# Cross-attention block on eight cores: four half chunks of the feed-forward part in two parts through the last seven attention slots

## The diff under test

Four half chunks, those of chunks 0 and 1, are made in two parts: five matmuls with the high part of the weights, and later three with its remainder. The high parts of the first two come in slot 73, ahead of the transposes of the last maxima; the other parts follow in slots 74 to 79. They go to the banks that the maxima used, as do all later chunks. After the last slot ScalarE takes two Gelus before it copies the last group's sums, and the turns, scalings, turns back and the projection of the last attention half come one to two chunks later among the chunks of the feed-forward part. The weight parts are loaded earlier, the last four of them in slots 53, 55, 56 and 57, and GpSimd copies parts 3, 4 and 5 in one go, ahead of the norm of that phase.

```diff
@@ -49,8 +49,10 @@
 ST, SM, OB, DB = 0, 3, 6, 7
 RING = 3
 TURN_BANKS = (SM, SM + 1, SM + 2, DB)
-ACC = (ST, OB)
-FB, FRING = 2, 4
+ACC = ((ST, ST + 1), (OB, ST + 2))
+FF_BANKS = (DB, SM, SM + 1, SM + 2)
+FRING = len(FF_BANKS)
+TAIL = ST + 2
 STORED = 2
 LAST = NG - 1
 Q_PARTS, K_PARTS = (0, 1, 0), (0, 0, 1)
@@ -59,13 +61,14 @@
 TILES = ["k2A", "k2B", "k2C", "qA", "kA", "qB", "kB", "qkC", "q0A", "q0B", "q0C", "q1A", "q1B", "q1C"]
 
 
-WA_LOAD_AT = ((1, 7), (1, 16), (2, 14), (2, 17), (3, 0), (3, 4))
+WA_LOAD_AT = ((1, 7), (1, 16), (2, 13), (2, 15), (2, 16), (2, 17))
 WEIGHTS_AT = (4, 9, 17)
 WA_LO_AT = (12, 13, 14)
 WB_LOAD_AT = (10, 19)
 
-FF_FIRST_AT = ((SLOTS - 3, 1), (SLOTS - 2, 1), (SLOTS - 1, 1))
-FF_FIRST_SIDES = ((0, 0), (0, 1), (1, 1))
+FF_HI_FIRST = (SLOTS - 7, 0)
+FF_FIRST_AT = {(SLOTS - 6, 1): (1, 0, "hi"), (SLOTS - 5, 1): (0, 1, "hi"), (SLOTS - 4, 1): (0, 0, "lo"),
+               (SLOTS - 3, 1): (0, 1, "lo"), (SLOTS - 2, 0): (1, 1, "lo"), (SLOTS - 1, 0): (1, 0, "lo")}
 
 PE_AT = {"turn 2": -5, "turn 3": -1, "by feature 1": 5, "turn 4": 5, "by feature 2": 7, "project 0": 13,
          "project 1": 13, "features 01": 19, "features 2": 20, "tile A": 21, "tile B": 21, "tile C": 21}
@@ -76,9 +79,9 @@
           "lo 2": 21, "tile A": 21, "tile B": 21, "tile C": 21}
 SP_AT = {"stack A": 11, "gather": 13, "spread": 19}
 
-FF_AT = {"turn": 0, "scale": 0, "by feature 1": 1, "round 1": 1, "split 1": 1, "round 0": 1, "by feature 2": 2,
-         "split 2": 2, "round 2": 3, "norm": 3, "wb hi 0": 4, "project": 4, "residual": 4, "wb hi 1": 6,
-         "wb lo 0": 6, "wb lo 1": 7, "features": 13}
+FF_AT = {"turn 2": 0, "turn 3": 0, "turn 4": 2, "scale 2": 1, "scale 3": 1, "scale 4": 2, "by feature 1": 3,
+         "round 1": 3, "split 1": 3, "round 0": 1, "by feature 2": 4, "split 2": 4, "round 2": 5, "wb hi 0": 4,
+         "project": 6, "residual": 6, "wb hi 1": 6, "wb lo 0": 6, "wb lo 1": 7, "norm": 7, "features": 13}
 
 PV_AT = {0: (10, 10, 14, 14), 1: (10, 10, 14, 14), 2: (10, 10, 14, 14), 3: (10, 10, 13, 13), 4: (9, 9, 11, 11)}
 MAXIMA_AT = 0
...
 
     def ff_bank(k, side):
 
-        return FB + (2 * k + (1 - side) + 1) % FRING
+        return FF_BANKS[(2 * k + (1 - side) + 1) % FRING]
 
     block = es.enter_context(nc.Block())
 
@@ -672,27 +671,42 @@
         smax(6, 0), smax(6, 1)
         pe.wait_ge(v_evac, 2 * NT)
 
-        def pair_of(r, f, sides=(1, 0)):
+        def chunk_todo(r, f, side):
+
+            cols, toks = slice(side * F + f * P, side * F + f * P + P), cols_of(r)
+            return products(part(wah, cols), part(wal, cols), part(h1, toks), part(h2, toks), DC)
+
+        with_wah, with_wal = (0, 1, 4, 6, 7), (2, 3, 5)
+
+        def first_chunk_hi(f, side):
+
+            pe.wait_ge(*lo_done(3, 1))
+            pe.wait_ge(*lo_done(3, 2))
+            pe.wait_ge(wa_hi, 2 * DC - 1 + side)
+            pe.wait_ge(*({3: (mt_evac, GROUPS), 4: (smax_used, 2 * SLOTS - 2), 5: (smax_used, 2 * SLOTS - 1),
+                          DB: (smax_used, 2 * SLOTS)}[ff_bank(f, side)]))
+            todo = chunk_todo(0, f, side)
+            for k in with_wah:
+                nc.tensor.matmul(ps[:, ff_bank(f, side), 0:HALF], *todo[k], start=(k == 0), stop=False)
+
+        def first_chunk_lo(f, side):
+
+            pe.wait_ge(wa_lo[0], 2 + (1 - side))
+            pe.wait_ge(wa_lo[1], 3 - (1 - side))
+            todo = chunk_todo(0, f, side)
+            for k in with_wal:
+                ins = nc.tensor.matmul(ps[:, ff_bank(f, side), 0:HALF], *todo[k], start=False, stop=(k == with_wal[-1]))
+            ins.then_inc(ag_ready, 1)
+
+        def pair_of(r, f):
 
             k = MC * r + f
-            toks = cols_of(r)
-            for side in sides:
+            for side in (1, 0):
                 if f == 0:
                     pe.wait_ge(*lo_done(3 + r, 1))
                     pe.wait_ge(*lo_done(3 + r, 2))
-                if k == 0:
-
-                    pe.wait_ge(wa_lo[0], 2 + (1 - side))
-                    pe.wait_ge(wa_lo[1], 3 - (1 - side))
-                    pe.wait_ge(smax_used, 2 * SLOTS)
-                if k == 1 and side == 0:
-                    pe.wait_ge(exp_done, 2 * SLOTS)
-                if k >= 2:
-                    pe.wait_ge(gate_ready if side else u_ready, k - 1)
-                cols = slice(side * F + f * P, side * F + f * P + P)
-                pe_products(ps[:, ff_bank(k, side), 0:HALF],
-                            products(part(wah, cols), part(wal, cols), part(h1, toks), part(h2, toks), DC),
-                            False).then_inc(ag_ready, 1)
+                pe.wait_ge(gate_ready if side else u_ready, k - 1)
+                pe_products(ps[:, ff_bank(k, side), 0:HALF], chunk_todo(r, f, side), False).then_inc(ag_ready, 1)
 
         def next_half(q, at):
 
@@ -725,14 +739,16 @@
                     for kt in range(NT):
                         if 2 * GH * G + pv_at(G % NG)[kt] == 2 * i + pair:
                             outputs(G, kt)
+                if (i, pair) == FF_HI_FIRST:
+                    first_chunk_hi(0, 0)
+                    first_chunk_hi(1, 1)
                 if pair == MAXIMA_AT and maxima_group(i):
                     maxima(maxima_group(i))
                 for q, at in ways(i, pair):
                     next_half(q, at)
                 if (i, pair) in FF_FIRST_AT:
-                    k = FF_FIRST_AT.index((i, pair))
-                    f, side = FF_FIRST_SIDES[k]
-                    pair_of(0, f, (side,))
+                    f, side, half = FF_FIRST_AT[i, pair]
+                    (first_chunk_hi if half == "hi" else first_chunk_lo)(f, side)
         for kt in range(NT):
             outputs(GROUPS - 1, kt)
 
@@ -748,19 +764,19 @@
             for t in range(HT):
                 toks = slice(t * P, t * P + P)
                 for n, (uu, wt) in enumerate(((u1, wbh), (u1, wbl), (u2, wbh))):
-                    ins = nc.tensor.matmul(ps[:, ACC[r] + t, 0:D], uu[:, f, toks], wt[:, f, :],
+                    ins = nc.tensor.matmul(ps[:, ACC[r][t], 0:D], uu[:, f, toks], wt[:, f, :],
                                            start=(f == 0 and n == 0), stop=(f == MC - 1 and n == 2))
                 if f == MC - 1:
                     ins.then_inc(acc_ready, 1)
 
-        free = last_turn_in_db()
+        free = (exp_done, 2 * SLOTS)
         for n in range(2 * MC):
-            if n < MC:
-                pair_of(0, n, {0: (), 1: (0,)}.get(n, (1, 0)))
-            else:
+            if 2 <= n < MC:
+                pair_of(0, n)
+            elif n >= MC:
                 down(0, n - MC)
-            if n == FF_AT["turn"]:
-                for G in range(3 * NG + STORED, GROUPS):
+            for G in range(3 * NG + STORED, GROUPS):
+                if n == FF_AT[f"turn {G % NG}"]:
                     turn(G, (exp_done, 2 * SLOTS))
             for c in (1, 2):
                 if n == FF_AT[f"by feature {c}"]:
@@ -908,7 +924,6 @@
                     next_half(q, at)
             if i in WEIGHTS_AT:
                 weight(2 + WEIGHTS_AT.index(i))
-        outputs(GROUPS - 1)
 
         def gelu(r, f):
             k = MC * r + f
@@ -926,8 +941,12 @@
             nc.scalar.activation(u1[:, f, :], u[:, k % 4, :], ACT.Copy).then_inc(u1_ready, 1)
 
         act.wait_ge(st_ready, 2 * SLOTS)
+        gelu(0, 0)
+        gelu(0, 1)
+        outputs(GROUPS - 1)
         for f in range(MC):
-            gelu(0, f)
+            if f > 1:
+                gelu(0, f)
             if f:
                 round_u(0, f - 1)
             for c in range(DC):
@@ -1126,8 +1145,8 @@
             nc.vector.scalar_tensor_tensor(out=u[:, k % 4, :], in0=ps[:, ff_bank(k, 0), 0:HALF],
                                            scalar=b1[:, f:f + 1], in1=gate[:, k % 2, :], op0=ALU.add,
                                            op1=ALU.mult).then_inc(u_ready, 1)
-            if f == FF_AT["scale"]:
-                for G in range(3 * NG + STORED, GROUPS):
+            for G in range(3 * NG + STORED, GROUPS):
+                if f == FF_AT[f"scale {G % NG}"]:
                     scale(G)
             for c in (1, 2):
                 if f == FF_AT[f"split {c}"]:
@@ -1257,7 +1276,8 @@
                 wa_lo_part(0)
             if q == 2:
                 wa_lo_part(2)
-                wa_hi_part(3)
+                for k in range(3, 2 * DC):
+                    wa_hi_part(k)
             norm(1 + q)
             normalize(1 + q)
             features_lo(1 + q)
@@ -1269,9 +1289,6 @@
             if q == 1:
                 wa_lo_part(1)
                 wa_hi_part(2)
-            if q == 2:
-                wa_hi_part(4)
-                wa_hi_part(5)
 
         def u_lo(r, f):
             k = MC * r + f
```

More of the change, by code:

```diff
@@ L421, in turn_wait, with tail_half @@
         return (v_evac, 1) if turn_bank(*turn) == DB else None
-    def last_turn_in_db():
-        return turn_done(max(n for n in range(len(turns)) if TURN_BANKS[n % len(TURN_BANKS)] == DB))
```

(14 more changed lines are left out.)

## The computation

```python
# per core: x (512, 320), context (512, 192), 20 heads of 16, feed-forward width 1280
h1 = _ln(x, n1_g, n1_b);  x = _attn(h1, h1, q1, k1, v1, o1_w, o1_b, 20) + x
h2 = _ln(x, n2_g, n2_b);  x = _attn(h2, context, q2, k2, v2, o2_w, o2_b, 20) + x
h3 = _ln(x, n3_g, n3_b)
proj = h3 @ ff_w1 + ff_b1
a, g = jnp.split(proj, 2, axis=-1)
return (a * jax.nn.gelu(g, approximate=False)) @ ff_w2 + ff_b2 + x
```

## The kernel as it stood

| what | value |
|---|---|
| median of 3 runs | 267.88 us (267.27 to 269.07) |
| the profiled execution | 267.67 us, span 265.9 us on its slowest core, core 6 |
| PE busy over that span | 234.0 us (88%) |
| DVE busy | 173.6 us (65%) |
| ACT busy | 155.4 us (58%) |
| POOL busy | 96.5 us (36%) |
| chain that ended last | PE 75%, ACT 7%, issue 7%, DVE 6%, DMA 3% |
| load of one part of the first feed-forward weight (war) | 640.0 KB, 4.7 us from issue to landing |
| the Gelu table load of ScalarE on core 0 | 1.28 us, begun at 195.84 us |

### One profiled run, no edit

The page is one execution under the profiler, slowest core; times in us unless marked ns, Lnnn a source line. Parts: engine busy times, 40 slices in busy tenths (PEclk is TensorE's granted clock), DMA queues, the critical chain, the costliest instruction groups (busy, mean ns, idle before and its releaser), DMA issues.

```text
span 265.9 us, 6571 instructions; the slowest of 8 cores (257.4 to 265.9 us)
## 1 busy us (share of the span) xinstructions
PE 234.0 (88%) x1895; PEld 171.6 (65%) x1895; DVE 173.6 (65%) x329; ACT 155.4 (58%) x304; POOL 96.5 (36%) x109
## 2 busy tenths in 40 slices
PE   0097999799999989999989999996999799999995
PEld 0085877555556656556656556653466799999994
DVE  6785377968888896888897788899400468432212
ACT  8355323878878485778486868587534546312221
POOL 7375700033041045315345816237010329533322
PEclk9999999779999999999999999999559999999999
DMA  6998933200120303240003277022130000010001
GB/s 138 278 351 298 346 135 73 47 3 24 25 68 1 102 22 103 73 140 3 2 23 101 73 223 241 3 55 114 37 128 2 0 2 0 4 49 1 2 1 49
DMA packets 12697, 22.21 MB, mean 84 GB/s; under 512 B 3656, under 2 KB 7192, under 8 KB 12664
## 3 DMA queue, kind: packets, MB, share of 16 engines
q1 hardware_dynamic: 11848, 19.57, 23.9%
q0 software_dynamic: 816, 2.23, 2.6%
HBM read 12.08 MB, written 1.74 MB: 52 GB/s over the span
## 4 chain that ended last, share of the span: by engine, by line
PE 75%; ACT 7%; issue 7%; DVE 6%; DMA 3%; ACTq 0%; SPq 0%; POOL 0%; DVEq 0%; POOLq 0%
PE ps L319 26%; PE ps L595 14%; PE ps L563 11%; PE ps L576 9%; PE ps L751 6%; ACT pr L827 3%; DMA wk2r<-wk 3%; DVE nm L1001 3%; PE ps L608 3%; PE ps L519 1%; PE ps L512 1%; ACT onraw L845 1%; DVE h L981 1%; PE ps L616 1%; PE ps L534 1%
## 5 line engine op out<-in xcount | busy, mean ns | idle before, releaser
L1001 DVE TENSOR_REDUCE nm<-ps 128x1 f32<-128x512 f32 x160 | 101.5, 683 | 21.2 <-PE ps L563 20.6
L827 ACT ACTIVATE pr<-ps 128x512 f32<-128x512 f32 x160 | 86.1, 600 | 19.9 <-PE ps L576 17.3
L576 PE MATMUL ps<-qs,ks 64*128 64x256 f32 x320 | 66.4, 323 | 4.5 <-ACT pr L827 4.4
L563 PE MATMUL ps<-ks,qs 63*128 63x512 f32 x160 | 61.8, 459 | 0.6 <-DVE nm L1001 0.2
L576 PEld LDWEIGHTS ps<-qs,ks 64*128 64x128 f32 x320 | 46.0, 197 | 12.1 <-issue 11.5
L595 PE MATMUL ps<-pr,v 128*17 128x256 f32 x640 | 45.5, 406 | 0.0
L563 PEld LDWEIGHTS ps<-ks,qs 63*128 63x128 f32 x160 | 28.0, 191 | 20.5 <-issue 19.6
L319 PE MATMUL ps<-h,wah 128*128 128x256 f32 x200 | 38.6, 288 | 0.0
L319 PEld LDWEIGHTS ps<-h,wah 128*128 128x128 f32 x200 | 31.4, 195 | 1.2 <-issue 1.1
L1279 POOL TENSOR_TENSOR u<-u 128x256 fp32r<-128x256 f32 x20 | 17.9, 902 | 23.3 <-ACT u L926 23.3
L918 ACT ACTIVATE gate<-ps,small_sb 128x256 f32<-128x256 f32 x20 | 9.4, 473 | 28.5 <-PE ps L319 28.5
(11 more groups left out here) (126 smaller groups left out, 343.2 us busy)
## 6 DMA issues: line engine op xcount, KB each, us to landing
war<-wa SPq DMA_DIRECT2D x6, 640.0 KB, 4.7
wbr<-wb SPq DMA_DIRECT2D x2, 800.0 KB, 4.6
outs<-onraw SPq DMA_DIRECT2D x8, 128.0 KB, 1.8
qs<-sq POOLq DMA_DIRECT2D x8, 128.0 KB, 2.4
wqk1r<-wqk SPq DMA_DIRECT2D x3, 320.0 KB, 9.9
qs<-sq SPq DMA_DIRECT2D x7, 128.0 KB, 2.4
ks<-sq_v SPq DMA_DIRECT2D x3, 256.0 KB, 5.2
ks<-sq_pr SPq DMA_DIRECT2D x3, 256.0 KB, 2.6
```

Source lines behind the costliest of these rows:

```text
L563: nc.tensor.matmul(ps[:, turn_bank("smax", i, qt), :], qs[rows_of(h, STACK), h // 2, toks], keys_of(p)[0][rows_of(h, STACK), h // 2, :], s ...
L576: ins = nc.tensor.matmul(ps[:, scores_bank(i, pair), (kt % 2) * HALF:(kt % 2) * HALF + HALF], keys_of(p)[0][rows_of(h, ROWS), h // 2, kt * ...
L827: nc.scalar.activation(pr_pairs[pair][:, i % ring, :, :].rearrange("p k n -> p (k n)"), ps[:, scores_bank(i, pair), :], ACT.Exp, scale=SCA ...
L1001: nc.vector.tensor_reduce(nm[:, G % 2, qt, row:row + 1], ps[:, turn_bank("smax", i, qt), :], AX_X, ALU.max, negate=True).then_inc(smax_use ...
```

## Timing with the edit

Run time went down by 1.0%.

The changed kernel took 265.81 us (median of 8 runs, 265.39 to 267.26) against 268.93 us before (8 runs, 267.27 to 269.73). The ratio is 0.9899, with a 95% interval from 0.9864 to 0.9934: 1.0% faster, where some 3% had been forecast. The profiled execution took 267.26 us, and its slowest core was core 2.

The account below looks back on a forecast made before the run. TensorE was taken to bound the kernel where the change acts, through idle time and lost clock. 267.9 - 2.9 (idle, net) - 5.6 (late clock) = 259.4 us; predicted 259.5 us, range 257 to 265.5.

Parts of the forecast that it names:

- The step that failed: Weight loads and GpSimd casts moved earlier: claimed to lie in slots with slack, with no time charged in the sum.
- a clock kept on some cores only: Late attention, denser slots: only some cores keep TensorE's clock, so the slowest stays near 265.0 us; no separate chance given.
- The other side: Three 640 KB loads delay the maxima's transfers, casts the norm; TensorE idles, clock falls earlier: about 270 us; slower 0.04.
- The idle terms: TensorE idle before the last maxima's transposes (1.10 us) and first turn back (2.12 us) removed: 3.2 us, perhaps 0.3 returned.
- the clock term: Slowest core, 186 to 200 us: denser slots keep TensorE's clock up on all cores, 5.6 us more; about 60 in 100.
- The early loss of clock: Slowest core, 30 to 60 us: granted clock 0.89, costing at most 3.3 us; no gain from it in the sum.

## Review

### Why the prediction was wrong

**The main cause of the small gain: the moved loads.** The forecast was 259.5 us, and the changed kernel took 265.81 us. The step that failed is the clause "The new load order and earlier GpSimd casts lie in slots with slack, I think", which priced the new load slots at nothing. With the load slots of the first feed-forward weights put back to those of before and all else kept, the changed kernel took 260.88 us, 0.971 of the time before (0.9657 to 0.9764); with the moved loads it took 0.9899 (0.9864 to 0.9934). The difference, 0.0189 x 269 = 5.1 us, is most of the miss of 6.3 us; the rest is that the gains came out 0.7 us smaller and that the kernel before took 268.93 us in these runs, not the 267.88 us from which the forecast started. The GpSimd casts had no part in it: they were still in one go in the kernel of 260.88 us. That 265.81 us lies near the 265.0 us given for a clock kept on some cores only is chance, as all cores kept it.

**How the loads cost it.** The program writes them into slots 53, 55 and 56, but SyncE issues in program order. It waits in slot 53 for the gather of the outputs, and behind that nothing makes it wait between the three loads. So 3 x 640 KB leave in one burst at 153.3 us (core 2), and the 4 KB of maxima for slot 60 are issued 1.6 us later. The scores of slot 60 waited 2.5 to 5.1 us for them on the eight cores; before, none waited. The clock of TensorE fell as well, to 0.74 and 0.58 in the windows of 160 to 165 and 165 to 170 us on core 2, on top of the wait. With the loads alone moved in the kernel before, the wait was there on all cores (2.3 to 4.8 us), and the time rose by 0.67% (0.21% to 1.14%), 1.8 us. The price up to slot 69 was nearly the same there (4.3 us against 5.1 us), but the fall of the clock near 160 us went with a cheaper late one: three cores had none, four a shorter one, one the whole. How the loads hold up the small transfer stays open. Ahead of all but one of the loads in SyncE's queue it was waited for by 0.5 us on one core and not at all on the others; issued by ScalarE, with the loads in flight, by 0.9 to 3.2 us. So its place among the loads matters, and so does something besides the place in SyncE's own queue, which no run separates.

**The other side was named, and its size and its chance were off.** The strongest way to the other side was this mechanism: three loads delay the small transfers of the maxima, TensorE idles, and its clock falls earlier, at about 270 us. It came true beside both gains, not instead of them, so it belonged in the sum as a term; it stood there as a rival, and slower by over 1% had 4 in 100. The casts delaying the norm, the other half of that sentence, had no part in it. What could be read beforehand: one load took 4.7 us from issue to landing, and the maxima are placed every four slots, at 152.57 and 159.06 us on core 2, so a slot is 1.6 us long, and loads in successive slots were bound to be in flight together. The program shows as well that SyncE waits for nothing between the loads of slots 53, 55 and 56.

**The idle terms held.** Forecast were 3.2 us of idle TensorE time removed, less 0.3 us given back: 1.10 us ahead of the last transposes of the maxima and 2.12 us ahead of the first turn back. Both are gone from the trace after, and what is new behind the end of attention is one wait of 0.4 us, at a down product that needs the low part of its weights. On cores with the full clock the time from slot 69 to the end went from 83.9 to 81.2 us, 2.7 us, where the sum has 2.9 us. One reading was loose: the thinly busy stretch from 182 to 186 us on core 6, said to lie behind the last maxima, holds the wait for them itself, so the thinness that the clock term starts from is in part the idle time of the other term. The line of the kernel before, core 6:

```profile
184.18 0.38 PE L608 MATMUL ps<-ident,nm 128*4 128x128 f32 x2 [1.11 <-DVE nm L1001]
```

With all parts packed into the last three slots and the load slots of before, this 1.1 us wait was back on all cores, and at full clock only 1.1 us were left of the 2.7.

**The clock term held.** Forecast were 5.6 us for the late fall of the clock (scaled from two upper bounds; 6.7 / 10.0 x 8.5 is 5.7), if the denser slots kept it up on all cores, with 60 in 100. They did: with the parts spread over slots 73 to 79 every core shows 1.00 from 180 to 200 us. The fall had cost 5.6 us on core 6, the slowest core of before: 89.5 us from slot 69 to the end against 83.9 us at full clock. With the same work packed into the last three slots the time was 266.13 us instead of 260.88 us, 5.2 us more, and the clock fell to 0.50 again on five of eight cores; 1.6 us of that are idle time that cores 0, 5 and 7 paid too, at full clock. Both gains together, with the load slots of before, came to 0.029 x 269 = 7.8 us where 8.5 had been forecast, and the loads took 5.1 us of them back.

**The early loss of clock** was left in by the forecast, and it is still there: between 30 and 60 us three cores show 0.89 to 0.94 after the change. The one with 0.89, core 2, is the slowest.

### What to carry to other kernels

A load that is moved to prepare for something else is a part of the change with a price of its own: look at which small transfers are issued while it is in flight and which engine waits for them. Read the moment of issue from the queue's timeline, and look for the waits between the issues in the program: loads with no wait between them leave in one burst, whatever step they are written into. Moving one urgent transfer ahead of the burst only hands the wait to the next one (with two of the three loads behind the maxima the spread inverses came late instead, and the kernel took 263.66 us, not 260.88 us). Filling a thinly busy stretch of TensorE with work that is due anyway can be worth more than the idle time that it fills, as it can keep the clock: the place of four half chunks alone was worth 5.2 us here, of which 1.6 us were idle time. And the time from a fixed event to the end of each core, compared among cores with and without a fallen clock, tells the price of the clock from that of the waits.

### What was not expected of the hardware

- A transfer of 4 KB, issued 1.6 us after the start of a burst of 3 x 640 KB, came into use only 7.7 us after its own issue (core 2); with one load ahead of it nobody waited. Issued by ScalarE instead of SyncE it was still waited for, 0.9 to 3.2 us on the eight cores.
- A fall of the clock neither spares a core the next one nor brings it: with the loads alone moved in the kernel before, all cores fell near 160 us, and of the late fall three were free, four had less and one had it whole; with the parts packed into the last three slots, four cores had both; with the parts spread and the loads put back, four cores had neither from 150 to 210 us.
